# POOL waits for each pair of the routing weights' scatters, in place of waiting for all 32 at the end

## The chip, the cores and the metric

The kernel runs on one core of a Trainium2 chip. The metric is the time on the device in microseconds (us); for the kernel before it is the median of three runs. The core's engines are TensorE (PE, with its weight loads as PEld), VectorE (DVE), ScalarE (ACT), GpSimd (POOL) and SyncE (SP). Each works through its own list of instructions, and they wait for one another by semaphores. DMAs are issued by SP, ACT or POOL, run on 16 shared DMA engines, and raise a semaphore by 16 when they have landed.

## The reference, cut to what matters

Input `x` is 16 sequences of 128 tokens with 512 values each. Six sublayers follow one another, each as layer norm of the input plus the sublayer: a grouped attention, a latent cross attention, a ternary FFN, a linear attention with decay, a causal cross attention, and a mixture of experts. The last is the one that the change touches:

```python
logits = x @ gate_weight.T                       # 2048 tokens, 8 experts
scores = softmax(logits)
topk_w, topk_idx = top_k(scores, 2)
combine = zeros((T, E)).at[arange(T)[:, None], topk_idx].add(topk_w)
gu = einsum('th,efh->tef', x, gate_up_weights)
act = silu(gu[..., :F]) * gu[..., F:]            # F = 352
y = einsum('tef,te,ehf->th', act, combine, down_weights)
sgu = x @ shared_gate_up.T                       # a shared expert of width 704 sees every token
y = y + (silu(sgu[:, :Fs]) * sgu[:, Fs:]) @ shared_down.T
```

## The kernel before, in words

The kernel runs its sublayers as phases, one after another: `gqa`, `latent`, `ternary`, `decay`, `causal`, and for the mixture of experts `shared` and `expert`. A phase holds its instructions in a block, one function for each engine (`@block.gpsimd` for POOL, and so on). At the end of a block all five engines meet, then each clears its share of the phase's semaphores (L131 to L156), they meet again, and the next phase starts.

The activations stay on the chip in `X`, 128 tokens by 512 values for each of 16 tiles. In `shared_ffn_phase` VectorE works out, for each token, the two experts with the highest scores, the weight of either (`S.score`, 128 by 32: column n < 16 is the lower-numbered expert of tile n, column n >= 16 the higher-numbered one of tile n - 16), and the row at which the token stands in a list sorted by expert (`S.pos`, in the same 32 columns). The list is cut into 39 tiles (`TILES`) of 128 slots, each tile belonging to one expert. Its rows lie in two tensors outside the chip's fast memory: `x_slots` (512 values for each slot) and `s_slots` (one value, the weight).

POOL fills both. It waits for the positions (`slots_done`), then issues 32 indirect DMAs (L1452) that scatter the rows of `X` to `x_slots`, with a wait after each eight until all so far have landed (`scattered`). Then it issues 32 more (L1457), each of which scatters one column of 128 weights of four bytes to `s_slots`. Each of these raises `scored` by 16 on landing, and at L1458 POOL waits until all 32 have landed. That is the last instruction of POOL in this phase.

Meanwhile TensorE, ScalarE and VectorE work on the shared expert: its weights come in two parts (`s` = 0 and 1), each with its products over all tokens, in halves of 1024 tokens; the sums go to `X` on VectorE (L1612, after the `scattered` waits of the first part, since `X` must have been read). VectorE splits the second part's weights into a high and a low half at L1511, in one instruction for the main piece. No engine but POOL waits for `scored`.

The `expert` phase then begins with SP, which loads the first four tiles of slots (L1793) and their weights (L1796), while POOL prepares the weights of the second and later experts. TensorE transposes the slot tiles (L1971) and multiplies. At the end POOL gathers the results from `y_slots` into `X`, and the last layer norm follows.

Of the kernel before, what the change touches and what calls it, by code (L numbers as in the profile page):

```python
# [113 lines left out]
class Phase:  # L114
# [11 lines left out]
    def sem(self, name):  # L126
        self.sems.append(self.ctx.enter_context(self.nc.semaphore(f"{self.name}_{name}")))
        return self.sems[-1]
# [1219 lines left out]
def shared_ffn_phase(nc, S, w):  # L1348
# [13 lines left out]
    with Phase(nc, "shared") as phase:  # L1362
# [26 lines left out]
        slots_done, rows_done, scattered, scored = sem("slots_done"), sem("rows_done"), sem("scattered"), sem("scored")  # L1389
# [46 lines left out]
        @block.sync  # L1436
        def _(sp):
            sp.dma_start(gw[:, :, :], w["router"]).then_inc(gw_in, 16)
            sp.dma_start(route[:, :], w["route"]).then_inc(route_in, 16)
            sp.dma_start(raw[:, :], w["experts"][E * P:(E + 1) * P, :]).then_inc(raw_in, 16)  # L1440
            sp.wait_ge(w_lo, A_DONE)
            sp.dma_start(raw[:, :], w["experts"][(E + 1) * P:(E + 2) * P, :]).then_inc(raw_in, 16)
            sp.wait_ge(w_lo, B_DONE)
            sp.dma_start(raw[:, :], w["experts"][0:P, :]).then_inc(raw_in, 16)

        @block.gpsimd
        def _(pool):
            pool.wait_ge(slots_done, 1)
            for t in range(B):
                for k in range(2):  # L1450
                    at = bass.IndirectOffsetOnAxis(ap=S.pos[:, k * B + t:k * B + t + 1], axis=0)
                    pool.indirect_dma_start(S.x_slots, at, S.X[:, t, :], None).then_inc(scattered, 16)  # L1452
                if t % GT == GT - 1:
                    pool.wait_ge(scattered, 16 * 2 * (t + 1))
            for n in range(2 * B):
                at = bass.IndirectOffsetOnAxis(ap=S.pos[:, n:n + 1], axis=0)
                pool.indirect_dma_start(S.s_slots, at, S.score[:, n:n + 1], None).then_inc(scored, 16)  # L1457
            pool.wait_ge(scored, 16 * 2 * B)  # L1458

# [184 lines left out]
        def _(pe):  # L1644
# [43 lines left out]
            def body(s, last):  # L1688
                for m in halves(pe, s):
# [4 lines left out]
                    def down(q):  # L1694
                        j, r = q % J, rows_of(s, q)
                        pe.wait_ge(hl_done, t + (2 * Q * s + q + 1))
                        if s == 0 and m == 0 and q in (0, J - 1):
                            pe.wait_ge(w_lo, A_DONE if q == 0 else A_DONE + 1)

                        if j == 0 and q:
                            pe.wait_ge(y_free, m * (2 * GT) + (B * s + (q // J) * GT))
                        for i in range(GT):
                            cols = slice(i * P, (i + 1) * P)
                            for (at, high), (_, low) in zip(down_w(weh, s, j), down_w(wel, s, j)):
                                ins = products(pe, yb[i][:, at:at + high.shape[1]], hh[r, q % 2, cols], hl[r, q % 2, cols],
                                               high, low, j == 0, j == J - 1 and at + high.shape[1] == DM)
                            ins.then_inc(down_done, 1)
# [508 lines left out]
```

## Time and profile before

| what | before |
|---|---|
| median of 3 runs | 2126.99 us (2125.27 to 2128.04) |
| the profiled execution's own time | 2122.77 us |
| its span, first to last instruction | 2121.0 us |
| TensorE, matmul | 1939.0 us, 91% |
| VectorE | 1044.0 us, 49% |
| ScalarE | 713.1 us, 34% |
| GpSimd | 388.2 us, 18% |
| mean granted TensorE clock | 0.969 |

Busy time and shares are of the one profiled execution. Times within it are us from its first instruction. A busy TensorE need not be at its peak, and an engine's idle time costs nothing unless the work that ends last waits for it. The two kernels' runs are compared by medians.

### The profile page before, as it was taken

Reading aid. Unit: us, or ns where it says so; the run is one execution under the profiler, and the core shown is the slowest. Engines: PE = TensorE matmul, PEld = TensorE weight load, DVE = VectorE, ACT = ScalarE, POOL = GpSimd, SP = SyncE. Lnnn points to the kernel's source line nnn. Section 1 sums busy time; section 2 is a strip of 40 time slices with the busy share of each in tenths; the row PEclk is TensorE's granted clock in tenths of the full one; section 3 lists DMA queues with packets and bytes.
Section 4 is the critical chain, followed back from the end, with each engine's and each line's share of the span. In section 5 each row is a group of like instructions: output and inputs, shape, how many; then the busy total and the mean of one; then the engine's idle time right before and its main releaser. Section 6 shows DMA issues by size and latency. Waiting matters only on the chain. (4 is left out here: it accounts for less than half of the span.)

```text
span 2121.0 us, 32697 instructions
## 1 busy us (share of the span) xinstructions
PE 1939.0 (91%) x12124; PEld 1580.6 (75%) x12124; DVE 1044.0 (49%) x1836; ACT 713.1 (34%) x2275; POOL 388.2 (18%) x339
## 2 busy tenths in 40 slices
PE   8999878999999979999799997999979999899991
PEld 6677666788888767777578875777767877899990
DVE  5666753455555455333444445577766333222224
ACT  4555624344444432121231101355543121233332
POOL 2110100000000037000021100000112640644335
PEclk9999999999999989999999998999999999999996
DMA  7211042000000022000192002000002400644257
GB/s 234 59 42 42 2 154 84 1 1 1 1 1 1 1 86 79 1 0 0 50 352 76 1 1 61 10 2 1 1 32 110 148 1 0 236 130 160 81 114 203
DMA packets 69246, 135.62 MB, mean 64 GB/s; under 512 B 13040, under 2 KB 30832, under 8 KB 67184
## 3 DMA queue, kind: packets, MB, share of 16 engines
q1 hardware_dynamic: 43248, 96.02, 13.0%
q0 software_dynamic: 7888, 27.94, 4.4%
q10 hardware_dynamic: 17968, 9.71, 1.8%
q8 instruction: 96, 1.57, 0.3%
q14 instruction: 46, 0.38, 0.1%
HBM read 90.36 MB, written 43.29 MB: 63 GB/s over the span
## 5 line engine op out<-in xcount | busy, mean ns | idle before, releaser
L1305 PE MATMUL banks<-ternary_xth,ternary_wq 128*128 (+1 forms) x352 | 139.8, 397 | 4.2 <-DVE ternary_wq L1235 2.9
L1305 PE MATMUL banks<-ternary_xtl,ternary_wq 128*128 (+1 forms) x352 | 138.4, 393 | 0.0
L97 PE MATMUL banks<-latent_vh,latent_cth 128*128 128x512 f32 x256 | 104.2, 407 | 3.5 <-DVE latent_ctl L1013 3.5
L477 ACT ACTIVATE causal_pr<-banks,causal_nb 128x128 f32<-128x128 f32 x256 | 90.1, 382 | 50.6 <-DVE causal_nb L597 50.6
L97 PE MATMUL banks<-weights,expert_xgh 128*128 x312 | 104.5, 335 | 2.4 <-DVE expert_xgl L1912 2.4
L477 ACT ACTIVATE gqa_pr<-banks,gqa_nb 128x128 f32<-128x128 f32 x256 | 90.1, 383 | 45.2 <-DVE gqa_nb L597 45.2
L99 PE MATMUL banks<-weights,expert_xgl 128*128 x312 | 101.3, 325 | 0.0
L98 PE MATMUL banks<-weights,expert_xgh 128*128 x312 | 101.2, 324 | 0.0
L98 PE MATMUL banks<-latent_vl,latent_cth 128*128 128x512 f32 x256 | 100.2, 391 | 0.0
L99 PE MATMUL banks<-latent_vh,latent_ctl 128*128 128x512 f32 x256 | 100.1, 391 | 0.0
L931 POOL TENSOR_TENSOR latent_rs<-latent_ve,mhalf 128x1 f32<-128x1 f32 x16 | 8.8, 549 | 489.7 <-DVE latent_ve L176 489.7
L970 ACT ACTIVATE latent_pt<-banks 128x1024 f32<-128x1024 f32 x32 | 32.9, 1027 | 189.2 <-PE banks L1107 189.2
L1264 DVE TENSOR_TENSOR ternary_hf<-ternary_sg,banks 128x512 f32<-128x512 f32 x44 | 30.2, 687 | 133.6 <-issue 80.1
L961 ACT ACTIVATE latent_pr<-banks,latent_nb 128x128 f32<-128x128 f32 x256 | 90.2, 373 | 0.0
L1205 ACT ACTIVATE ternary_sg<-banks 128x512 f32<-128x512 f32 x44 | 26.3, 598 | 189.2 <-PE banks L1305 189.2
L97 PE MATMUL banks<-latent_xgh,latent_ch 128*128 128x256 f32 x256 | 78.0, 305 | 9.4 <-DVE latent_xgl L1007 4.5
L1305 PEld LDWEIGHTS banks<-ternary_xth,ternary_wq 128*128 128x128 f32 x352 | 66.7, 190 | 22.0 <-DVE ternary_xtl L70 4.1
L1013 DVE TENSOR_TENSOR latent_ctl<-banks,latent_cth 128x512 fp32r<-128x512 f32 x64 | 42.8, 689 | 71.5 <-ACT latent_cth L948 71.5
L1317 PE MATMUL banks<-ternary_wq,ternary_hh 128*128 128x512 f32 x176 | 70.6, 401 | 8.1 <-DVE ternary_hl L1268 5.8
L1305 PEld LDWEIGHTS banks<-ternary_xtl,ternary_wq 128*128 128x128 f32 x352 | 66.8, 190 | 14.0
L627 DVE TENSOR_TENSOR X<-X,banks 128x512 f32<-128x512 f32 x48 | 33.0, 688 | 82.1 <-PE banks L99 82.1
L98 PE MATMUL banks<-latent_xgl,latent_ch 128*128 128x256 f32 x256 | 73.0, 285 | 0.0
(437 smaller groups left out, 5502.9 us busy)
## 6 DMA issues: line engine op xcount, KB each, us to landing
x_slots<-decay_zeros SPq DMA_DIRECT2D x39, 256.0 KB, 3.1
y_slots<-decay_zeros SPq DMA_DIRECT2D x39, 256.0 KB, 3.4
expert_xin<-x_slots SPq DMA_DIRECT2D x39, 256.0 KB, 2.8
y_slots<-expert_ys SPq DMA_DIRECT2D x39, 256.0 KB, 2.1
weights_raw<-in_expert_experts SPq DMA_DIRECT2D x4, 2176.0 KB, 9.4
gqa_tw<-in_ternary_w ACTq DMA_DIRECT2D x4, 2112.0 KB, 10.3
ternary_raw<-in_ternary_w SPq DMA_DIRECT2D x11, 768.0 KB, 4.1
expert_raw<-in_expert_experts POOLq DMA_DIRECT2D x3, 2176.0 KB, 9.9
```

Of the source, the lines that this page charges most:

```text
L97: pe.matmul(out, wh, xh, start=first, stop=False, **kw)
L98: pe.matmul(out, wh, xl, start=False, stop=False, **kw)
L99: return pe.matmul(out, wl, xh, start=False, stop=last, **kw)
L477: a = act.activation(pr[:, h, c, :], S.bank[2 * h + c // 4][:, (c % 4) * P:(c % 4 + 1) * P], ACT.Exp, bias=nb[:, h, c:c + 1], accum_out=su ...
L627: dve.tensor_tensor(row, row, bank, ALU.add).then_inc(free_d, 1)
L961: a = act.activation(pr[:, c, :], S.bank[x][:, j * P:(j + 1) * P], ACT.Exp, bias=nb[:, c:c + 1], accum_out=sums[:, c:c + 1])
L970: act.activation(pt[:, :, :], pair(1), ACT.Copy).then_inc(pt_done, 1)
L1013: dve.tensor_tensor(ctl[:, x, :], S.bank[2 + x], f32(cth[:, x, :]), ALU.subtract).then_inc(ct_lo, 1)
L1205: act.activation(sg[:, j % 2, :], gate[j % 2][:, :], ACT.Sigmoid).then_inc(sig_done, 1)
L1264: dve.tensor_tensor(hf[:, j % 2, :], sg[:, j % 2, :], up[j % 2][:, :], ALU.mult).then_inc(hf_done, 1)
L1305: a = pe.matmul(dst[:, :], wq[:, j, m, c * P:(c + 1) * P], x[:, c, toks], start=c == 0 and n == 0, stop=c == C - 1 and n == 1)
L1317: a = pe.matmul(yb[i][:, :], h[:, j % 2, i * P:(i + 1) * P], wq[:, j, 2, :], start=j == 0 and n == 0, stop=j == J - 1 and n == 1)
```

## The change

Ahead of every second scatter of the weights but the first, POOL waits until all weight scatters issued so far have landed. These are 15 waits, for n = 2, 4, ... 30. The wait for all 32 behind the loop stays.

```diff
             for n in range(2 * B):
                 at = bass.IndirectOffsetOnAxis(ap=S.pos[:, n:n + 1], axis=0)
+                if n and n % 2 == 0:
+                    pool.wait_ge(scored, 16 * n)
                 pool.indirect_dma_start(S.s_slots, at, S.score[:, n:n + 1], None).then_inc(scored, 16)
             pool.wait_ge(scored, 16 * 2 * B)
```

## Rows read from the trace of the kernel before

**Rows 1.** The page's first part: busy us, share of the span, instructions
```profile
PE 1939.0 (91%) x12124; PEld 1580.6 (75%) x12124; DVE 1044.0 (49%) x1836; ACT 713.1 (34%) x2275; POOL 388.2 (18%) x339
```

**Rows 2.** Busy time by stretch, over the second part of the shared phase
```profile
core 0: us, PE busy (x) PEld busy (x) DVE busy (x) ACT busy (x) POOL busy (x), PEclk, DMA share, GB/s
1680.00:1720.00 40.00, 39.73 (x198) 33.53 (x196) 14.41 (x16) 8.04 (x9) 30.96 (x29) 1.00 0.03 1
1720.00:1730.00 10.00, 7.72 (x27) 6.30 (x28) 2.82 (x5) 2.17 (x4) 4.13 (x4) 0.83 0.01 0
1730.00:1800.00 70.00, 69.71 (x301) 55.58 (x301) 21.34 (x32) 11.82 (x20) 0.00 (x0) 1.00 0.00 0
```

**Rows 3.** POOL's timeline: start us, us, engine, line, operation [idle before <-releaser]
```profile
1677.52 0.96 POOL L1452 DMA_INDIRECT x_slots<-X,pos  x1 [0.30 <-issue]
1680.50 1.08 POOL L1457 DMA_INDIRECT s_slots<-score,pos  x1 [2.02 <-DMA x_slots<-X,pos]
1681.88 0.95 POOL L1457 DMA_INDIRECT s_slots<-score,pos  x1 [0.30 <-issue]
...
1697.03 1.05 POOL L1457 DMA_INDIRECT s_slots<-score,pos  x1 [0.30 <-issue]
...
1714.79 0.96 POOL L1457 DMA_INDIRECT s_slots<-score,pos  x1 [0.30 <-issue]
1716.05 5.02 POOL L1457 DMA_INDIRECT s_slots<-score,pos  x1 [0.30 <-issue]
1721.38 0.95 POOL L1457 DMA_INDIRECT s_slots<-score,pos  x1 [0.31 <-issue]
...
1723.90 1.15 POOL L1457 DMA_INDIRECT s_slots<-score,pos  x1 [0.30 <-issue]
1804.40 0.10 POOL L1819 MEMSET expert_spare<- 128x1 f32 x1 [79.35 <-POOLq L132]
```

**Rows 4.** TensorE's timeline, last matmul of the phase, first of the next
```profile
1801.97 0.39 PE L99 MATMUL banks<-weights,shared_hl 64*128 64x512 f32 x1
1807.25 1.12 PE L1971 MATMUL banks<-ident,expert_xin 128*128 128x128 f32 x4 [4.89 <-DMA expert_xin<-x_slots]
```

**Rows 5.** VectorE's timeline: subtractions, and the last sums of the phase
```profile
1680.06 0.69 DVE L1618 TENSOR_TENSOR shared_hl<-shared_hf,shared_hh 128x512 fp32r<-128x512 f32 x1 [0.70 <-ACT shared_hh L1487]
1696.56 0.69 DVE L1618 TENSOR_TENSOR shared_hl<-shared_hf,shared_hh 128x512 fp32r<-128x512 f32 x1 [0.70 <-ACT shared_hh L1487]
1715.55 4.69 DVE L1511 TENSOR_TENSOR weights<-weights_raw,weights 128x4352 fp32r<-128x4352 f32 x1 [5.99 <-ACT weights L1476]
...
1747.83 0.69 DVE L1618 TENSOR_TENSOR shared_hl<-shared_hf,shared_hh 128x512 fp32r<-128x512 f32 x1 [0.78 <-ACT shared_hh L1487]
1800.44 2.76 DVE L1612 TENSOR_TENSOR X<-X,banks 128x512 f32 x4 [1.17 <-PE banks L99]
```

**Rows 6.** The chain that ended last, at the next phase's start
```profile
1804.39 2.81 DMA expert_xin<-x_slots
```

**Rows 7.** Landing of weight scatters: all; first two; those at 1714.79, 1716.05, 1721.38, 1723.90
```profile
DMA to landing us min/median/max: 5.1/6.2/9.9
...
DMA to landing us min/median/max: 5.8/6.3/6.7
...
DMA to landing us min/median/max: 5.4/5.4/5.4
...
DMA to landing us min/median/max: 9.9/9.9/9.9
...
DMA to landing us min/median/max: 5.8/5.8/5.8
...
DMA to landing us min/median/max: 6.1/6.1/6.1
```

**Rows 8.** The last token scatter, issued at 1677.52: time to landing
```profile
DMA to landing us min/median/max: 2.7/2.7/2.7
```

## The prediction

> **What bounds the kernel now.** I read the page first: over the whole span TensorE is 91% busy and GpSimd (POOL) 18% [rows 1], so a wait added on POOL costs nothing by itself. It costs only where something on the path waits for POOL. That place is one: the end of the shared FFN's block, where all five engines meet before the expert phase starts. Nothing else reads the semaphore `scored`.
>
> The table of stretches tells what sets that end: from the first weight scatter on, TensorE works 39.73 of 40 us, then 7.72 of 10 and 69.71 of 70, while POOL is busy only until 1725 and not at all afterwards [rows 2]. POOL's own timeline has the 32 weight scatters (L1457) from 1680.50, one per 1.26 us (0.96 busy and 0.30 to the next), the last issued at 1723.90, and then nothing until a memset of the expert phase at 1804.40 [rows 3]. The row of that memset gives this idle time as 79.35 us, ended by the meeting at L132. The others arrive much later: TensorE's last matmul starts at 1801.97 [rows 4], and the last sums of VectorE (DVE) run 2.76 us from 1800.44, to 1803.2 [rows 5]. After that the chain of waits goes on through the reload of the token slots at 1804.39 [rows 6]. So DVE sets the end, at 1803.2. The last scatter issues at 1723.90 and lands 6.1 us later [rows 3, 7], at 1730.0. POOL thus has 73 us to spare.
>
> **The change part by part.** No DMA is added, removed or moved past another queue: the same 32 scatters go out in the same order on POOL's queue. 15 waits are added (before scatters 2, 4, ... 30), each until all scatters issued so far have landed; the wait at the end stays. Behind each waiting instruction only later scatters are queued, and, after the last, POOL's arrival at the meeting. The waits on `scattered`, for which DVE's sums wait in this phase, all come before and don't move.
>
> *What a pair takes.* Now: 2 x 1.26 = 2.52 us. After: the second scatter starts 1.26 after the first, lands L after its own start, and POOL wakes. The wake is read from the wait there is now: the last token scatter starts at 1677.52, lands 2.7 later, at 1680.2, and the next instruction starts at 1680.50 [rows 3, 8], about 0.27 us (the 2.02 us idle ahead of it less the 2.7 - 0.96 = 1.74 from the scatter's end to its landing). So a pair takes 1.26 + L + 0.27 = L + 1.53, and the 16 pairs, the final wait included, 16 x (L + 1.53).
>
> *L* is what the trace doesn't show for a pair alone. Scatters of 512 B of weights land between 5.1 and 9.9 us after their start, median 6.2, while the 256 KB token scatter needs 2.7 [rows 7, 8]. The 9.9 belongs to the scatter whose issue alone took 5.02. The ones most like a second of a pair are those with no scatter close behind: the one at 1714.79, after which the next was held up, 5.4; and the last of all, at 1723.90, 6.1. In the other direction, second scatters after a silence, with others following: 6.7 for the one at 1681.88 (the larger of the first two), 5.8 for that at 1721.38 [rows 7]. I take the mean of the first two, 5.75, because a pair's second has nothing close behind it either. The bounds are 2.7 below and 6.7 above. Then a pair takes 7.28 us and the 16 take 116.5 us: 1680.5 + 116.5 = 1797.0.
>
> *A stall that stays.* The scatter at 1716.05 took 5.02 instead of 0.96, while DVE subtracted the 128x4352 weights (L1511, 4.69 us from 1715.55) [rows 3, 5]. It ended 0.83 us after DVE's instruction. Other hits are small: the first, 1.08, and one at 1697.03, 1.05, each also 0.8 us behind the end of a DVE subtraction (L1618) [rows 3, 5]. In the new order the pair that starts at 1680.5 + 5 x 7.28 = 1716.9 falls in the same 4.69 us; its first issue would end at 1721.1 instead of 1717.9, so 3.2 us more. POOL then arrives at 1800.2. If the pair falls beside it, 1797.0.
>
> *The sum.* 1800.2 against 1803.2: POOL is still not last, by 3.0 us, and the change costs 0. What hides the 73 us (1730.0 to 1803) is the second half of the shared FFN, 70 us of TensorE work. That cover is then used up: beyond it every us of L costs 16 us, one for each pair. The break-even is L = (1803.2 - 1680.5 - 3.2)/16 - 1.53 = 5.94 us with the stall, 6.14 without it. That is as near to the rows as a margin can be: the median of all 32, 6.2, lies above it.
>
> Is there a gain to be had? Spacing out the issues could take load off something on the path. TensorE is at full clock and fully busy over the first 40 us, with POOL issuing [rows 2]. DVE's small subtractions take 0.69 us beside POOL's issues and 0.69 us after them [rows 5], so nothing lies in them either. I exclude a gain from POOL's issues.
>
> Two rules of the Trainium skill bear on L. The page "DMA: Bandwidth & Descriptors", section "Anatomy of one DMA — SWDGE (gpsimd) path", fits a DMA issued from GpSimd as 2.0 us plus its bytes at 436 GB/s, which for 512 B is 2.0 us; by it the 16 pairs would take an estimated 16 x 3.53 = 56 us and the change would be hidden with over 60 us left. The trace contradicts it for these scatters: 5.4 to 6.7 us, so I don't use it for the sum. The same page, section "Latency and other measured facts", says that the fixed part shrinks when the memory is under less load, which with two scatters in flight in place of four or five would speak for a smaller L than I took; the rows can't settle it.
>
> **Against the median.** The profiled execution took 2122.77 us with a span of 2121.0; the median of the runs is 2126.99. The sum is 0 on 2122.77, so 2127.0 in terms of the median. A measurement of this kernel tells about 0.2%, 4.25 us, from no change; its three runs alone lie within 2.8 us.
>
> **The rivals.**
> 1. *POOL is last (slower).* Landing under these scatters isn't helped by the pause, L is 6.2 or more, and the end of the block waits for POOL. For: the median of 6.2 and the 6.7 of the second scatter of the burst, which is just the position of a pair's second. Against: the 5.4 with nothing behind it. Price: with 6.2, 16 x 7.73 + 3.2 = 126.9, POOL at 1807.4, +4.2 us; with 6.7, 16 x 8.23 + 3.2 = 134.9, POOL at 1815.4, +12.2 us, 2139. It starts to cost at L = 5.94 and passes 0.2% at 6.2. The chain of waits would then run through the last scatters, and the token reload starts later by the same amount.
> 2. *Landing is quick when little is in flight.* If the 5 to 7 us come from scatters queueing on each other, L falls towards the 2.7 of the token scatter, the pairs take 16 x 4.23 = 68 us, and POOL is done at 1748, or 1752 with the stall. For: four or five scatters are in flight at any time now (6.2 / 1.26). Against: the very first, with nothing before it, needs 5.8 [rows 7]. Time: 2127.0 as well.
> 3. *The waits don't hold.* If a wait passed at once the scatters would go out as before and POOL would be done at 1730. Only if the landings came before the next issue, which the 5.1 minimum against 1.26 excludes. Time 2127.0.
> 4. *Faster.* POOL's issues cost DVE or TensorE something now that the rows don't separate. Nothing in the rows speaks for over 4 us.
>
> **How the numbers follow.** My forecast, that L is 5.1 to 5.94 and the waits are covered: 0.48. Rival 2: 0.15. Rival 3: 0.01. Rival 1: 0.32, of which about a third (L from 5.94 to 6.2) costs under 4.25 us and two thirds, 0.22, more. Rival 4: 0.04. So faster 0.04; same 0.48 + 0.15 + 0.01 + 0.10 = 0.74; slower 0.22. The range: below, the profiled execution, 2122.8, as the spread of the runs; above, rival 1 up to L = 6.5, 16 x 8.03 + 3.2 = 131.7, POOL at 1812.2, +9.0, so 2136. Outside are L above 6.5, 0.12, and gains, 0.04.
>
> **What would show it right or wrong.** In POOL's timeline the scatters should come in pairs, 7.28 us from one pair's start to the next, with an idle time of some 5 us before the first of each pair, ended by the DMA of the weights. L is read as the landing time of the even-numbered and odd-numbered scatters: 5.4 to 6.1 for the second of a pair. One pair should be held up by some 3 us near 1717. POOL's wait at the meeting should shrink from 79.35 us to a few, and the memset should stay near 1804.4. TensorE's last matmul of the phase should start at 1802.0 as before. The forecast is wrong if POOL's last landing is after 1803.2 with the memset later than 1804.4, or if TensorE's work before 1802 got shorter or longer.

## The result, and the profile after

The changed kernel takes 2146.39 us (median of 10 runs, 2140.95 to 2151.31), the kernel before 2127.52 (10 runs): 18.9 us more, a ratio of 1.0088 with a 95% interval of 1.0073 to 1.0103. The forecast was no change, 2127.0, with a range up to 2136; it was wrong. What happened is the first rival, POOL arriving last at the end of the shared block, at a higher price than that rival was given.

The profiled execution took 2142.39 us with a span of 2140.6. Busy time by stretch after the change, to be held against [rows 2]:

```profile
1680.00:1720.00 40.00, 40.00 (x201) 34.07 (x200) 13.54 (x17) 8.65 (x9) 10.42 (x11) 1.00 0.03 8
1730.00:1800.00 70.00, 69.85 (x303) 56.04 (x302) 20.68 (x31) 12.17 (x20) 16.61 (x18) 1.00 0.01 0
1800.00:1810.00 10.00, 3.74 (x16) 2.38 (x14) 3.44 (x5) 0.08 (x1) 1.91 (x2) 0.78 0.00 0
1810.00:1824.00 14.00, 0.00 (x0) 0.00 (x0) 0.00 (x0) 0.00 (x0) 1.92 (x2) 0.50 0.00 0
```

The first column of numbers is the length of the stretch, and the next five are the busy times of TensorE, its weight loads, VectorE, ScalarE and POOL. TensorE works through the shared phase as before. What is new is the last row: 14 us in which no engine but POOL does anything, and POOL only 1.92 us, two issues. POOL's timeline, as in [rows 3], shows the pairs:

```profile
1679.07 0.96 POOL L1452 DMA_INDIRECT x_slots<-X,pos  x1 [0.30 <-issue]
1682.05 1.07 POOL L1459 DMA_INDIRECT s_slots<-score,pos  x1 [2.02 <-DMA x_slots<-X,pos]
1683.42 0.96 POOL L1459 DMA_INDIRECT s_slots<-score,pos  x1 [0.30 <-issue]
1691.78 0.96 POOL L1459 DMA_INDIRECT s_slots<-score,pos  x1 [7.39 <-DMA s_slots<-score,pos]
...
1717.07 0.96 POOL L1459 DMA_INDIRECT s_slots<-score,pos  x1 [5.85 <-DMA s_slots<-score,pos]
1718.34 4.29 POOL L1459 DMA_INDIRECT s_slots<-score,pos  x1 [0.30 <-issue]
1729.38 0.96 POOL L1459 DMA_INDIRECT s_slots<-score,pos  x1 [6.75 <-DMA s_slots<-score,pos]
...
1797.26 0.96 POOL L1459 DMA_INDIRECT s_slots<-score,pos  x1 [0.30 <-issue]
1802.32 0.96 POOL L1459 DMA_INDIRECT s_slots<-score,pos  x1 [4.10 <-DMA s_slots<-score,pos]
...
1811.67 0.96 POOL L1459 DMA_INDIRECT s_slots<-score,pos  x1 [0.30 <-issue]
1824.15 0.10 POOL L1821 MEMSET expert_spare<- 128x1 f32 x1 [11.53 <-POOLq L132]
```

The idle time in brackets is that between the end of a pair's second issue and the next pair. It differs from pair to pair, 4.10 to 7.89 us. POOL's waits sum it up (total us, times, longest):

```profile
POOL s_slots L1459 <- DMA s_slots<-score,pos: 91.6, 15, 7.9
POOL expert_spare L1821 <- POOLq L132: 11.5, 1, 11.5
```

The landing of the scatter issued at 1811.67, VectorE's last sums, and the next phase's first load, from three views:

```profile
DMA to landing us min/median/max: 5.9/5.9/5.9
...
1801.97 2.76 DVE L1614 TENSOR_TENSOR X<-X,banks 128x512 f32 x4 [1.17 <-PE banks L99]
...
1824.14 1.28 SPq L1795 DMA_DIRECT2D expert_xin<-x_slots  x3
```

The next phase begins at 1824.14 instead of 1804.39 [rows 6], 19.75 us later, and these lines account for it:

- 1.53 us: this execution reached the same place later. VectorE's sums end at 1804.73 (1803.20 before [rows 5]), and the weight scatters began at 1682.05 (1680.50 before [rows 3]). It is no part of the change.
- 12.8 us: the last pair lands at 1811.67 + 5.9 = 1817.6, after VectorE's end at 1804.73.
- 5.4 us: from that landing to the next phase's first load it takes 6.6 us. Before the change it took 1804.39 - 1803.20 = 1.2 us from VectorE's end.

From there to the end the two executions take the same, 316.5 us (2140.6 - 1824.14) after and 316.6 (2121.0 - 1804.39) before, so the idle stretch costs nothing further.

The last part isn't in the prediction at all. The trace holds a record for it that the views leave out, POOL's closing instruction of the block (start, us, engine, instruction, line):

```
before: 1730.19 5.28 GpSimd DRAIN kernel.py:1739
after:  1817.72 5.28 GpSimd DRAIN kernel.py:1741
```

It took as long before the change, but at 1730, beneath TensorE's work. After the change it starts right behind the last landing and ends at 1823.0, 1.1 us ahead of the first load.

So there are two questions. Why does a pair land later than the 5.75 us that I took (L, counted from the second scatter's issue)? And are the 5.3 us of closing a price of their own?

### The profile page after: what moved, and what is told of

It is laid out like the page before. It is cut to its first block and busy times, and to the rows that moved or that the text cites. A ratio compares the mean times of both kernels' runs of the same rounds, so it can differ in the third digit from the quotient of the medians.

```text
span 2140.6 us, 32697 instructions
## 1 busy us (share of the span) xinstructions
PE 1944.1 (91%) x12124; PEld 1584.2 (74%) x12124; DVE 1044.6 (49%) x1836; ACT 713.4 (33%) x2275; POOL 387.1 (18%) x339
## 3 DMA queue, kind: packets, MB, share of 16 engines
q1 hardware_dynamic: 43248, 96.02, 12.8%
## 5 line engine op out<-in xcount | busy, mean ns | idle before, releaser
L99 PE MATMUL banks<-latent_xgh,latent_cl 128*128 128x256 f32 x256 | 72.8, 284 | 0.0
```

The costliest lines, as they stand in the source:

```text
L99: return pe.matmul(out, wl, xh, start=False, stop=last, **kw)
```

## The experiments

L in all of these is read from the idle time in brackets: it runs from the end of the second issue (0.96 after its start) to 0.27 after the landing, so L is the idle time plus 0.69. (Where a second issue itself was held up, what it took beyond 0.96 is left out.) In the changed kernel 91.6/15 = 6.1 us of idle time give an L of 6.8 over the first 15 pairs; the last has 5.9, and the mean is 6.74.

**Four scatters to a wait (quads), ten executions.**

```diff
-                if n and n % 2 == 0:
+                if n and n % 4 == 0:
```

> The changed kernel with a wait for each four scatters in place of each two (7 waits for 15). Theory A (the loss is POOL's arrival at the end of the block, so only what passes VectorE's end at 1803 costs): a group of four takes 3 x 1.26 + L + 0.27; with L of 7 to 9 us, 8 groups take 88 to 104 us, so POOL is done waiting by 1771 to 1790, and with 5.3 us for closing the block still ahead of 1803: time as before the change, 2127.5, ratio 1.000. Theory B (each wait costs its share of the 18.9 us wherever it stands): 7/15 of it, +8.8 us, 1.0041.

2130.06 us against 2128.54, ratio 1.0011 (0.9995 to 1.0027): no change that can be told. The waiting is still there, and it is hidden:

```profile
POOL s_slots L1459 <- DMA s_slots<-score,pos: 41.3, 7, 7.2
...
1764.77 0.96 POOL L1459 DMA_INDIRECT s_slots<-score,pos  x1 [0.30 <-issue]
1806.67 0.10 POOL L1821 MEMSET expert_spare<- 128x1 f32 x1 [40.94 <-POOLq L132]
```

POOL stands 41.3 us in seven waits and still issues its last scatter at 1764.77, 40 us ahead of the meeting. A wait on POOL costs only when POOL is last (theory A); the 8.8 us of theory B didn't appear. Counted from the last issue of a group, L is 41.3/7 + 0.69 = 6.6 us with four in flight, much as the 6.7 with two.

**The weights further apart in memory (apart512, apart64), ten executions each.** The 15 waits stay; each scatter still writes 128 times 4 bytes. Only where they go is changed. The zeroing and the reloading of `s_slots` follow the new spacing, and VectorE has one more small instruction.

```diff
-        S.s_slots = nc.dram_tensor("s_slots", (SLOTS, 1), F32).ap()
+        s_wide = nc.dram_tensor("s_slots", (SLOTS * 128, 1), F32).ap()
+        S.s_flat, S.s_slots = s_wide, s_wide.rearrange("(s w) n -> s (w n)", w=128)[:, 0:1]
 ...
+                dve.tensor_scalar(S.pos_s[:, :], posf[:, :, :].rearrange("p k t -> p (k t)"), 128.0, None, ALU.mult).then_inc(slots_done, 1)
 ...
+            pool.wait_ge(slots_done, 2)
 ...
-                at = bass.IndirectOffsetOnAxis(ap=S.pos[:, n:n + 1], axis=0)
+                at = bass.IndirectOffsetOnAxis(ap=S.pos_s[:, n:n + 1], axis=0)
 ...
-                pool.indirect_dma_start(S.s_slots, at, S.score[:, n:n + 1], None).then_inc(scored, 16)
+                pool.indirect_dma_start(S.s_flat, at, S.score[:, n:n + 1], None).then_inc(scored, 16)
```

At each ... lines are left out, those of the zeroing and the reloading among them. For 64 bytes the factor is 16 in place of 128.

> The changed kernel with each slot's weight in 512 bytes of its own: the positions of the weights are multiplied by 128, one more small VectorE instruction; each scatter still writes 128 x 4 bytes, with the same 15 waits. Theory 1 (weights of one expert's tokens lie side by side, and writes into the same stretch of memory go one after another; 40 to 64 of a pair fall into one 256 byte stretch): L falls from 6.7 us on average towards the 2.7 of the token scatter, POOL's last landing comes at about 1750, time as before the change, 2127.5. Theory 2 (a 4 byte write takes that long wherever it goes): L stays at 6.7 and the time at 2146.

> As the kernel with 512 bytes for each weight, but with 64 bytes (positions times 16). Theory 1, if the stretch that serializes is 64 bytes or less: L as with 512 bytes, near 2.7. If it is larger (256 bytes hold 4 weights now in place of 64): L between, 3 to 4 us. In both, POOL is done before 1775 and the time is as before the change, 2127.5. Theory 2: L 6.7, time 2146.

With 512 bytes 2130.00 us, ratio 1.0010 (0.9998 to 1.0023); with 64 bytes 2128.93, ratio 0.9991 (0.9977 to 1.0006). The whole loss is gone, with all waits in place. POOL's timeline with 512 bytes:

```profile
1700.49 0.96 POOL L1460 DMA_INDIRECT s_slots<-score,pos_s  x1 [1.43 <-DMA s_slots<-score,pos_s]
1701.76 0.96 POOL L1460 DMA_INDIRECT s_slots<-score,pos_s  x1 [0.30 <-issue]
1704.15 0.96 POOL L1460 DMA_INDIRECT s_slots<-score,pos_s  x1 [1.43 <-DMA s_slots<-score,pos_s]
...
1812.45 0.10 POOL L1823 MEMSET expert_spare<- 128x1 f32 x1 [61.10 <-POOLq L132]
```

The idle time is 1.43 us in most pairs, with 512 bytes and with 64, so L is 2.1. A 4 byte write isn't slow by itself (theory 2 falls); it is slow beside other writes.

By the Trainium skill, page "DMA: Bandwidth & Descriptors", section "Anatomy of one DMA — SWDGE (gpsimd) path", a DMA from GpSimd takes 2.0 us plus its bytes at 436 GB/s. The 2.1 us here agree with it, with each weight 512 bytes from the next; the 6.7 us of the changed kernel don't.

**A wait after every scatter (singles), one execution.**

```diff
-                if n and n % 2 == 0:
+                if n:
```

> The changed kernel with a wait after every weight scatter (31 waits). Theory 1 (writes into one stretch of memory go one after another; one scatter has up to some 60 of them in a stretch, as a pair has): L of a single scatter 5 to 6.5 us, a step of L + 0.27, 32 of them 170 to 215 us, POOL done at 1853 to 1897 and with 5.3 us for closing the next phase starts 55 to 100 us later than before: 2180 to 2230. Theory 3 (the landing is long because two scatters of a pair write into each other's stretch; alone a scatter is quick): L near 2.1, 32 x 2.4 = 77 us, POOL done at 1760, time as before the change.

One execution took 2211.02 us against 2119.81, 91 us more, and the last scatter lands at 1885. With a single scatter in flight, each idle time belongs to one scatter alone, that of the row before:

```profile
1688.88 1.06 POOL L1459 DMA_INDIRECT s_slots<-score,pos  x1 [2.02 <-DMA x_slots<-X,pos]
1698.62 0.95 POOL L1459 DMA_INDIRECT s_slots<-score,pos  x1 [8.68 <-DMA s_slots<-score,pos]
...
1743.35 0.95 POOL L1459 DMA_INDIRECT s_slots<-score,pos  x1 [5.46 <-DMA s_slots<-score,pos]
1746.53 0.95 POOL L1459 DMA_INDIRECT s_slots<-score,pos  x1 [2.23 <-DMA s_slots<-score,pos]
...
1752.36 0.95 POOL L1459 DMA_INDIRECT s_slots<-score,pos  x1 [4.87 <-DMA s_slots<-score,pos]
1761.15 0.95 POOL L1459 DMA_INDIRECT s_slots<-score,pos  x1 [7.84 <-DMA s_slots<-score,pos]
...
1850.97 0.95 POOL L1459 DMA_INDIRECT s_slots<-score,pos  x1 [4.89 <-DMA s_slots<-score,pos]
1853.44 0.96 POOL L1459 DMA_INDIRECT s_slots<-score,pos  x1 [1.51 <-DMA s_slots<-score,pos]
```

Scatter 0, issued at 1688.88, was waited for 8.68 us; scatter 7, at 1743.35, for 2.23; scatter 9, at 1752.36, for 7.84; scatter 26, at 1850.97, for 1.51. The instruction is the same each time, and only the addresses differ. A scatter alone isn't quick (5.8 us on average over the 32), so theory 3 falls. The addresses follow from the inputs: I worked out each token's two experts and its slot, and counted how many of a scatter's 128 weights fall into the same aligned 256 bytes of `s_slots` (64 weights; aligned to the tensor's start), the largest count for each scatter:

| scatter | most weights in one 256 bytes | L, us |
|---|---|---|
| 26 | 21 | 2.2 |
| 7 | 24 | 2.9 |
| 13 | 29 | 3.6 |
| 27 | 36 | 5.0 |
| 31 | 45 | 6.1 |
| 12 | 57 | 7.4 |
| 9 | 64 | 8.5 |
| 0 | 64 | 9.5 |

Over all 32 scatters the correlation of L with this count is 0.97, and the straight line is 0.14 us for each write, less 0.44. (Scatter 0 took 1.06 us to issue, which is counted; the one at 1725.67 was held up in its issue by 2.8 us, which is taken off.) With stretches of 512 bytes the correlation is 0.80, with 128 bytes 0.61. With stretches of 256 bytes whose borders are moved by 128 bytes it is 0.41, so the alignment matters too. With 64 bytes or 32 there is nothing to correlate: every scatter has a full 64 bytes, 16 weights, somewhere, so a stretch of that size (theory 1a below) doesn't explain why they differ.

**Spacings between (apart8, apart16, apart32), one execution each,** to try that count by changing it. The edit is as above with 2, 4 and 8 in place of 128.

> Each slot's weight in 16 bytes of its own, with the 15 waits. Weights 4 bytes apart landed in 6.7 us on average after the issue, 64 and 512 bytes apart in 2.1. Theory 1a (the stretch that serializes is 64 bytes): 4 weights in a stretch in place of 16, so L well below half way, 2.1 to 3.5 us, time as before. Theory 1b (a larger stretch, of which 64 bytes apart leaves too few writes to show): 16 bytes apart still has 16 weights in 256 bytes, L 3 to 4.5; POOL is done before 1780 and the time is as before too.

> Each slot's weight in 32 bytes of its own, with the 15 waits. Theory 1a (a stretch of 64 bytes): 2 weights share one, L 2.1 to 2.6 us. Theory 1b (a larger one): between that of 16 bytes and the 2.1 of 64. A stretch of 32 bytes or less: 2.1. Time as before in all.

> Each slot's weight in 8 bytes of its own, with the 15 waits. With a wait after each scatter the landing of the 32 scatters went from 2.2 to 9.5 us and grew with the number of its weights that fall into one aligned 256 bytes (21 to 64), by about 0.14 us each, 4.0 us at 32. Theory 1b (writes into one 256 byte stretch go one after another): 8 bytes apart every pair has 32 in its fullest stretch, so L is 3 to 4.2 us and about equal for all pairs, where it went from 4.8 to 8.6 before; POOL done by 1782 and the time as before the change. If the stretch is smaller or the count isn't what matters: L as scattered as it was (a range of over 2 us) or already 2.1.

POOL's waits for the weight scatters (total us, times, longest) with 8, 16, 32, 64 and 512 bytes for each weight, in this order:

```profile
POOL s_slots L1460 <- DMA s_slots<-score,pos_s: 47.6, 15, 3.9
POOL s_slots L1460 <- DMA s_slots<-score,pos_s: 24.2, 15, 2.4
POOL s_slots L1460 <- DMA s_slots<-score,pos_s: 23.0, 15, 2.5
POOL s_slots L1460 <- DMA s_slots<-score,pos_s: 25.5, 15, 3.3
POOL s_slots L1460 <- DMA s_slots<-score,pos_s: 23.2, 15, 2.4
```

With 4 bytes it was 91.6. At the meeting POOL then stood idle for 38.8 us with 8 bytes, 60.0 with 16 and 61.2 with 32, so it wasn't last in any of them. At 8 bytes every pair's fullest 256 bytes hold 32, and L is 47.6/15 + 0.69 = 3.9 us on average, 3.0 to 4.6 over the pairs; the line from the single scatters says 4.0 at 32. The upper end is 0.4 above what was expected, and the pairs are more alike than the 4.8 to 8.6 with 4 bytes, but not equal. At 16 bytes the line gives 16 x 0.14 - 0.44 = 1.8, under the 2.1 that a scatter needs anyway, and L is 2.3 on average, with 32 bytes and more 2.2 to 2.4. The expectation of 3 to 4.5 us there was too high, as was that of 3 to 4 with 64 bytes for a stretch over 64: I had both before the line was known. So three kinds of runs agree on a stretch of about 256 bytes in which writes cost some 0.14 us each, as if one after another. The count isn't the whole of it: taken over both scatters of a pair, its correlation with the changed kernel's 16 values of L is 0.69.

The trace's records of DMA packets narrow down where the time goes. With a wait after every scatter the last packet of a scatter ended 0.77 us after the end of its issue instruction, in 30 of 32, quick or slow alike. That is mostly 1.7 us after the start of the issue, and it was so in most pairs with 512 bytes too. Only the 16 increments of the semaphore differ: the last came 2.1 us after the issue in most pairs with 512 bytes, and 2.2 to 9.5 us after it here. So the delay lies between the packets' recorded ends and the increments; what holds the writes up there isn't shown.

The three spacings took 2132.06 us (8 bytes, against 2129.25), 2131.68 (16) and 2132.58 (32, both against 2119.81). Executions of one kernel lie up to 13 us apart, so these single ones are read by their traces alone.

**What closing costs (drain, ten executions; drainfew, one).** The kernel before the change, with POOL held at the end until VectorE is done, long after its scatters landed:

```diff
             pool.wait_ge(scored, 16 * 2 * B)
+            pool.wait_ge(y_free, 2 * B)
```

> The kernel before the change, with one more wait as POOL's last instruction in the shared phase: until VectorE's last sums are made (1803.2), long after the scatters landed at 1730. Theory C (POOL's closing of the block takes 5.3 us whenever it comes, since it has issued indirect DMAs; before the change it lay hidden behind TensorE's work): the next phase's first load starts about 6.5 us after VectorE's last sums instead of 1.2, time +5.3 us, 2132.8, ratio 1.0025. Theory D (the 6.6 us between the last landing and the next phase in the changed kernel belong to the landing of the last pair, and closing costs nothing once the DMAs have landed): 1.2 us and the time as before, 2127.5.

2133.62 us against 2128.54, ratio 1.0024 (1.0011 to 1.0037): 5.1 us. VectorE's last sums and the next phase's first load:

```profile
1804.40 2.76 DVE L1613 TENSOR_TENSOR X<-X,banks 128x512 f32 x4 [1.17 <-PE banks L99]
...
1813.85 1.75 SPq L1794 DMA_DIRECT2D expert_xin<-x_slots  x4
```

From 1807.16 to 1813.85 it takes 6.7 us, where it took 1.2. Theory C holds: the closing has its price whenever it comes, though POOL's last scatter had landed 74 us before. The second kernel is the same with `range(2)` for the loop over the weight scatters and the wait for them cut to two; it leaves out 30 of the 32 scatters, so the other weights stay zero.

> The kernel before the change with POOL waiting at the end for VectorE's last sums, as in the run that cost 5.1 us, and with only 2 of the 32 weight scatters (the rest of the weights stay zero), so POOL has issued 34 indirect DMAs in this phase in place of 64. If closing the block takes time for each indirect DMA issued: 34/64 of 5.28, 2.8 us, and the next phase's first load starts about 4 us after VectorE's last sums in place of 6.7. If it is one fixed time: 5.3 us and 6.7.

```profile
1807.14 2.76 DVE L1613 TENSOR_TENSOR X<-X,banks 128x512 f32 x4 [1.18 <-PE banks L99]
...
1814.14 1.75 SPq L1794 DMA_DIRECT2D expert_xin<-x_slots  x4
```

From 1809.90 it takes 4.2 us. The records of the closing instruction:

```
drain:    1807.42 5.28 GpSimd DRAIN kernel.py:1740   64 indirect DMAs issued in the phase
drainfew: 1810.16 2.83 GpSimd DRAIN kernel.py:1740   34 indirect DMAs
```

5.28/64 and 2.83/34 are both 0.083 us, so in this phase POOL's closing takes that for each indirect DMA that it has issued. The rule rests on these two points. At the end of the five phases before, in which POOL issues no DMA, the same instruction takes 0.65 to 0.85 us, and at the end of the expert phase, after 32 indirect and 5 direct DMAs, 3.85 us, where 32 times 0.083 would be 2.7.

## Why the prediction was wrong

**Where the cost would arise: right.** Only the end of the block could make POOL's waits count. TensorE and VectorE did the phase's work as before, and the run with four scatters to a wait shows 41 us of waiting that cost nothing.

**The pattern: right.** Pairs are 1.26 apart within, and POOL wakes 0.27 us after a landing. One pair was held up by VectorE's 4.7 us subtraction: predicted 3.2 us, measured 4.29 - 0.96 = 3.3, on the scatter at 1718.34.

**The term that failed: L.** I took 5.75 us, and the mean is 6.74. Sixteen times the difference is 15.8 us, which is why POOL was done waiting at 1817.7 and not at 1800.2 (1801.7 by this execution's later start). The step behind it was the choice of the two scatters "with no scatter close behind" as models for a pair's second. What moves L isn't what follows, it is above all how many of the weights are neighbours, and my two were scatters 27 and 31, of the pairs that landed quickest. In the changed kernel their pairs took 4.8 and 5.9 us, much as I took them to; the first pair took 8.1. I had argued from two samples of something that varies, without asking what made it vary. The median of 6.2, the rival's number, was nearer. It too was no landing time of a scatter: with several in flight on one semaphore, a view that counts 16 increments for each can't tell whose they are. It gives the first scatter 5.8 us [rows 7], and alone this one took 9.5.

**The term that was missing: closing, 5.3 us.** I took POOL's arrival to be its last landing. With it, my own L would have put POOL at 1805.5, 2.3 us past VectorE, which is still within 0.2%. So L decides the outcome, and closing makes the size: 12.8 us from L alone would have been 2139.8, outside the range already; with 5.4 it is 18.2, and 18.9 were measured.

**The chances.** The break-even stood at 5.94 with a median of 6.2 in hand, and still the covered case had the larger chance. I let L end at 6.5 in the range. A cost that is multiplied by 16 at the edge of its cover needed the range of all readings, 6.7 at the least: 2139 by the prediction's own sum.

**The rivals.** The first came true with a higher price. The second, quick landing with little in flight, fell: one alone takes 2.2 to 9.5 us. What landed in 2.1 us were weights that lie apart. The third and fourth, waits that don't hold and a gain, fell as well: the scatters went out in pairs, and the time rose.

## What to carry to other kernels

A wait on an engine off the path is free until that engine is last at the next meeting, so compare its arrival, closing time included, with the end of whoever is last now, and multiply any doubt in one wait by the number of waits. Before a landing time is taken from a trace for another order of issue, ask what its spread comes from: here it was the data's addresses. Scattered small writes should not be neighbours in memory where somebody waits for them one after another; 64 bytes for each weight in place of 4 removed the whole loss here, and by their traces 16 and 8 bytes kept POOL from being last.

## What the runs showed of the hardware

- A scatter of 128 times 4 bytes landed 2.1 us after its issue in most pairs when the destinations were 16 bytes or more apart (2.2 to 2.4 on average), and, alone in flight, 2.2 to 9.5 us when they were neighbours, about 0.14 us for each write into the fullest 256 bytes. The DMA packets' records ended mostly 1.7 us after the issue in both.
- With neighbours as destinations, four scatters in flight landed as late after the last issue as two, 6.6 and 6.7 us; one alone took 5.8 on average.
- Closing the shared block took POOL 2.83 us after 34 indirect DMAs and 5.28 us after 64, 0.083 us for each, long after they had landed too; closing a block without DMAs of POOL took it 0.65 to 0.85 us.
